# Gates spread by DMA and multiplied on GpSimd, softmax in the query banks, and a new order of the iteration

## The chip, the core and the metric

The kernel runs on one core of a Trainium2 chip. The metric is the device time of one execution in microseconds. Before the change the median of three runs is 323.88 us (322.04 to 323.96).

## What is computed

The input is 16 x 512 tokens of 128 features, f32. Each token is layer-normalised to `xn`, and then

- local attention: q, k, v = `xn @ w + b` with 16 heads of 8 features; each token attends to the 7 tokens around it (3 on each side, inside its own sequence); softmax over those 7; `attn @ v`, then `@ w_o + b_o`;
- a mixture of experts: logits `xn @ Wg.T + bg` over 8 experts, the two largest are taken and their softmax is the pair of gates; every expert has `h = gelu(xn @ W1[e].T)` (64 wide) and `2.0 * h @ W2[e].T`; the two chosen ones are summed with their gates.

The result is `x + attention + experts`.

## The kernel before

**Tiling.** The 8192 tokens lie as 128 partitions x 64 places: each partition holds 64 successive tokens, so that the 7 neighbours of a token are at neighbouring places of the same partition (plus a halo of 6 places). The 64 places are worked in 8 groups (`GROUPS`) of 8 places (`GROUP`), and a group in two halves of 4 places, so that a half is 128 x 512. All 8 experts' hidden values are computed for all tokens and multiplied by gates that are zero for the six that aren't chosen; the 512 hidden features are 4 chunks (`CHUNKS`) of 128, two experts each, so `hid` has 8 tiles of 128x512 in a group (4 chunks x 2 halves).

**Stages.** For a group n: GpSimd turns VectorE's statistics into scale and shift (`scale_group`), ScalarE normalises to `xn`, TensorE transposes (`transposes`), ScalarE and VectorE split the result into high and low parts (`x_hi`, `x_lo`), TensorE projects each place (`project`, three passes into the banks `rounds`, which are `front0`, `front1` and `chain1`), and ScalarE evicts v, k, q and the logits (`group_in`). VectorE picks the two experts in 12 dependent small steps (`choose`), ScalarE takes exponentials (`gate_exp`) and GpSimd normalises the gates (`weigh`, small dependent steps at L369, the last at L388). TensorE transposes the gates (`gates_T`, L1019) and multiplies them by a selection matrix (`gates_spread`, L1031), so that each bank `gbank` holds the gates of one chunk on all 128 partitions; VectorE multiplies `hid` by them into `hidg` (`gate_chunks`, L784). `experts_out` (L984) contracts `hidg` with W2 into `ybank`.

**Attention of a group t.** VectorE's `products` (L696) forms all q*k products of a half, 128x3584, into `prod0` or `prod1`. The sum over a head's 8 features is done on TensorE for the first half (`scores_T` L961, then `scores` L969, into the bank `chain0`) and on VectorE for the second (`scores` L707, into `chain1`). Then, for both halves, maximum (L726), subtraction into `sc` (L732), exponential on ScalarE (L518), sum (L740) and reciprocal (L744) on VectorE, normalisation on GpSimd (`probabilities`, L396), and attention weights times v on VectorE (`weighted`, L752, 128x3584, written over `prod`). TensorE sums over the window and transposes in one (`attention_out`, L1052, 28 transposes accumulated), ScalarE copies out, `project_out` (L1060) adds to `ybank`, ScalarE copies `ybank` out (L545) and GpSimd adds it to X (`result`, L360); SP stores each group from X.

**Order.** The order is written out by hand: each engine has a function `body(t)` that works group t's attention, group t+1's hidden layer and gates and group t+2's front (transposes, projection). An engine executes its own list strictly in order and waits for counters (`s_...`) of the others. `body` runs for t = 0, in a hardware loop for t = 1 to 4, and unrolled for 5, 6 and 7. VectorE's small steps of `choose` are filled with the next statistics (`fillers`). A buffer `prod0` is free for `products(t+1, 0)` when `attention_out(t, 0)` is done, `prod1` when `attention_out(t, 1)` is.

## Time and profile before

| | before |
|---|---|
| median of three runs | 323.88 us |
| the profiled execution | 321.77 us |
| its span, first to last instruction | 320.0 us |
| mean granted clock of TensorE | 0.989 |
| VectorE busy | 294.6 us (92%) |
| TensorE matmuls busy | 292.0 us (91%) |
| TensorE weight loads busy | 271.8 us (85%) |
| ScalarE busy | 173.2 us (54%) |
| GpSimd busy | 120.9 us (38%) |

The profiled execution's time holds the span and 1.8 us around it. Busy times of the weight loads overlap those of the matmuls. A granted clock of 1.00 means TensorE's 2.4 GHz, 0.50 its other level of 1.2 GHz. GpSimd's busy time includes time in which an issued instruction could not yet proceed.

### The profile page before, as it was taken

The numbers are of one execution on the slowest core, as the hardware profiler recorded it, in microseconds if no ns is written. First come the engines' busy times: TensorE is split into PE (matmuls) and PEld (weight loads), VectorE is DVE, ScalarE is ACT, GpSimd is POOL, SyncE is SP. The second block draws the span as 40 slices with busy tenths as digits, with TensorE's granted clock in tenths as the row PEclk, the third lists the DMA queues.
The fourth block names the chain that finished last, engine by engine and source line by source line (L and its number), as shares of the span: only waits on it lengthen the run. The fifth ranks groups of instructions, "written<-read, shape, count | busy, mean of one in ns | idle before, by whom it ended". The sixth has DMA issues, their size and how long they took to land.

```text
span 320.0 us, 6186 instructions
## 1 busy us (share of the span) xinstructions
PE 292.0 (91%) x2112; PEld 271.8 (85%) x2112; DVE 294.6 (92%) x400; ACT 173.2 (54%) x430; POOL 120.9 (38%) x198
## 2 busy tenths in 40 slices
PE   3789999799989998999989998999999998996966
PEld 3787799589978997899978997899989998796965
DVE  4867699999999999999999999999999999999994
ACT  1188764748556555748556545738565743721301
POOL 2757505501583029701582039601750066210120
PEclk9979999999999999999999999999999999999979
DMA  7645000000010000100010000100010001000101
GB/s 203 196 140 165 19 2 1 0 2 0 3 67 2 0 0 0 66 0 0 0 66 0 0 0 0 66 0 2 0 66 2 1 3 66 2 0 0 68 0 68
DMA packets 4270, 10.19 MB, mean 32 GB/s; under 512 B 606, under 2 KB 1884, under 8 KB 4252
## 3 DMA queue, kind: packets, MB, share of 16 engines
q1 hardware_dynamic: 2764, 8.78, 8.1%
q10 hardware_dynamic: 1488, 1.18, 1.3%
q8 instruction: 11, 0.18, 0.2%
q14 instruction: 7, 0.06, 0.1%
HBM read 5.76 MB, written 4.19 MB: 31 GB/s over the span
## 4 chain that ended last, share of the span: by engine, by line
PE 40%; DVE 25%; POOL 16%; issue 13%; DMA 2%; ACT 2%; DVEq 1%; POOLq 0%; SPq 0%; ACTq 0%
PE chain L1052 10%; PE ybank L984 8%; POOL g_w L369 8%; DVE prod L696 8%; PE front L1004 6%; PE gbank L1031 5%; POOL g_sum L369 4%; DVE hidg L784 3%; PE chain L1004 3%; DVE chain L707 2%; PE gbank L1019 2%; DVE g_dif L660 2%; PE front L927 2%; DMA prod<-in_x_dram 2%; PE front L910 2%
## 5 line engine op out<-in xcount | busy, mean ns | idle before, releaser
L752 DVE TENSOR_TENSOR prod<-sc,KV 128x3584 f32<-128x3584 f32 (+1 forms) x22 | 65.6, 3005 | 0.7 <-POOL sc L396 0.7
L696 DVE TENSOR_TENSOR prod<-KV 128x3584 f32<-128x3584 f32 (+1 forms) x16 | 63.2, 3953 | 1.3 <-ACT KV_end L479 1.2
L984 PEld LDWEIGHTS ybank<-w_sb,hidg 128*128 128x128 f32 x512 | 62.4, 192 | 2.0
L360 POOL TENSOR_TENSOR X<-X,oT_sb 128x512 f32 (+1 forms) x14 | 19.2, 1373 | 116.7 <-ACT oT_sb L545 116.7
L984 PE MATMUL ybank<-w_sb,hidg 128*128 128x128 f32 x512 | 63.0, 275 | 0.0
L1052 PE MATMUL chain<-const_sb,prod 128*128 128x128 f32 x448 | 53.1, 278 | 3.1 <-DVE prod L752 3.1
L1052 PEld LDWEIGHTS chain<-const_sb,prod 128*128 128x128 f32 x448 | 51.1, 144 | 3.8 <-DVE prod L752 3.3
L784 DVE TENSOR_TENSOR hidg<-hid,gbank 128x512 f32<-128x512 f32 x64 | 41.3, 683 | 6.2 <-PE gbank L1031 3.0
L369 POOL TENSOR_TENSOR g_w<-g_exp,g_sel 128x64 f32<-128x64 f32 x8 | 24.4, 3048 | 34.0 <-DVE g_sel L675 34.0
L961 PE MATMUL chain<-const_sb,prod 128*112 128x128 f32 x256 | 29.3, 273 | 2.7 <-DVE prod L696 2.7
L524 ACT ACTIVATE oT_sb<-chain 128x512 f32<-128x512 f32 x16 | 9.6, 599 | 40.6 <-PE chain L1052 40.5
L506 ACT ACTIVATE hid<-front 128x512 f32<-128x512 f32 x48 | 27.8, 597 | 6.7 <-PE front L1004 4.2
L707 DVE TENSOR_REDUCE chain<-prod 128x448 f32<-128x3584 f32 x8 | 31.2, 3895 | 0.2
L961 PEld LDWEIGHTS chain<-const_sb,prod 128*112 128x112 f32 x256 | 28.5, 174 | 2.9 <-DVE prod L696 2.9
L1031 PE MATMUL gbank<-gT,sel_r 128*128 128x512 f32 x64 | 23.6, 435 | 1.5 <-ACT gT L513 0.8
L513 ACT ACTIVATE gT<-gbank 16x512 fp32r<-16x512 f32 x16 | 8.5, 578 | 25.4 <-PE gbank L1019 25.4
L490 ACT ACTIVATE KV<-front 128x256 f32<-128x256 f32 (+1 forms) x48 | 18.4, 384 | 6.9 <-PE front L927 5.6
L1004 PE MATMUL front<-x_hi,w_lo 128*128 128x512 f32 x48 | 20.1, 419 | 0.6 <-ACT hid L506 0.6
L396 POOL TENSOR_TENSOR sc<-sc,srec 128x448 f32<-128x448 f32 x16 | 15.2, 972 | 14.2 <-DVE srec L744 14.2
L445 ACT ACTIVATE xn<-X,group_shift,group_rstd 128x128 f32 (+1 forms) x48 | 19.1, 483 | 0.0
L1004 PE MATMUL front<-x_hi,w_hi 128*128 128x512 f32 x48 | 19.0, 395 | 0.0
L1004 PE MATMUL front<-x_lo,w_hi 128*128 128x512 f32 x48 | 18.9, 394 | 0.0
(159 smaller groups left out, 592.2 us busy)
## 6 DMA issues: line engine op xcount, KB each, us to landing
X<-in_x_dram SPq DMA_DIRECT2D x8, 512.0 KB, 3.5
out_dram<-X SPq DMA_DIRECT2D x7, 512.0 KB, 2.6
out_dram<-X SPq DMA_DIRECT2D x2, 256.0 KB, 2.0
prod<-in_x_dram SPq DMA_DIRECT2D x2, 168.0 KB, 5.2
prod<-in_w_dram ACTq DMA_DIRECT2D x1, 256.0 KB, 5.1
w_sb<-in_w_dram ACTq DMA_DIRECT2D x1, 256.0 KB, 6.4
prod<-in_w_proj_dram ACTq DMA_DIRECT2D x1, 196.0 KB, 4.7
prod<-in_const_dram ACTq DMA_DIRECT2D x1, 160.0 KB, 5.3
```

The lines of the kernel that those rows point to most:

```text
L360: nc.gpsimd.tensor_tensor(xs, xs, y_sb[h][:].rearrange("p (j n) -> p j n", j=HALF), ALU.add).then_inc(s_res, 1)
L369: nc.gpsimd.tensor_tensor(out, in0, in1, alu).then_inc(s_weigh, 1)
L506: act.activation(hid[:, i, :], rounds[i % 3][:], ACT.Gelu).then_inc(s_hid, 1)
L696: nc.vector.tensor_tensor(spread(prod[h][:, 0, 0:1], [DIM, WINDOW], [WINDOW * DIM, HALF], [1, DIM]), spread(q, [0, WINDOW], [DIM, HALF], [ ...
L707: nc.vector.tensor_reduce(chain[1][:, 0:HALF * WH], spread(prod[1][:, 0, 0:1], [HEAD_DIM, HALF * WH], [1, HEAD_DIM]), AX, ALU.add).then_in ...
L752: last = nc.vector.tensor_tensor(spread(prod[h][:, 0, first * DIM:first * DIM + 1], [HD, WINDOW], [HEAD_DIM, pairs], [1, HEAD_DIM]), sprea ...
L784: nc.vector.tensor_tensor(hidg[:, i, :], hid[:, i, :], gbank[i % 2][:], ALU.mult).then_inc(s_hidg, 1)
L961: last = nc.tensor.matmul(chain[0][0:WH, j * P:(j + 1) * P], p, ident, is_transpose=True, start=d == 0, stop=d == HEAD_DIM - 1)
L984: last = nc.tensor.matmul(ybank[h][:, j * DIM:(j + 1) * DIM], hidg[:, h * CHUNKS + m, j * P:(j + 1) * P], w2_sb[:, m, :], start=False, sto ...
L1004: last = nc.tensor.matmul(rounds[i % 3][:], a[:, m * P:(m + 1) * P], b[:, h * HALF:(h + 1) * HALF, :], start=a is w1_lo, stop=a is w1_hi a ...
L1031: nc.tensor.matmul(gbank[i % 2][:], sel_r[:, m * P:(m + 1) * P], gT[:, h * HD:(h + 1) * HD], start=True, stop=True)\
L1052: last = nc.tensor.matmul(chain[h][:, j * P:(j + 1) * P], prod[h][:, k, j * DIM:(j + 1) * DIM], ident, is_transpose=True, start=k == 0, st ...
```

## The change

- The gates are no longer multiplied on VectorE into `hidg`. GpSimd multiplies `hid` in place (`gated`), and `experts_out` reads `hid`.
- The spreading matmuls, `sel_r` and `gbank` are gone. `gates` is one 128x128 tile in f32, transposed by one matmul instead of eight; ScalarE copies it to `gT` (64x128), SP stores that to DRAM and reads it back with four broadcasting DMAs (each 64 partitions x 4 chunks x 2 KB) into `spread_gates` (`spread_out`). The factor 2.0 is multiplied into W2 once, on ScalarE.
- The two banks that were `gbank` are now `qbank`: ScalarE copies q there (`q_in`), `products` reads q from PSUM, and scores, maximum, subtraction (in place) and the exponential's input are all in these banks.
- `x_hi` and `x_lo` have two buffers each. On TensorE `project(t+2)` comes after `scores(t)` and before `experts_out(t)`; `transposes(t+3)` end the iteration; `gates_T(t+1)` stands after the first four chunks of `hidden(t+1)` and before `attention_out(t, 0)`.
- GpSimd's order is gating, results, probabilities, `weigh(t+1)`, `scale_group(t+4)`. VectorE's is first product, `low_part(t+2)`, second product, scores, maxima and subtractions, `choose(t+1)`, sums and reciprocals, statistics of t+4, both weighted products.
- All loops over the groups are unrolled.

The diff, cut to its core:

```diff
-            with sp.Fori(0, GROUPS - 1) as n:
+            def spread_out(n):
+                sp.wait_ge(s_gT_sb, n + 1)
+                if past(n, 1):
+                    for h in range(2):
+                        sp.wait_ge(s_gates_in[h], 32 * n)
+                sp.dma_start(gates_dram.rearrange("e (j p) -> (e j) p", j=GROUP), gT[:])\
+                    .then_inc(s_gates_out, 16)
+                sp.wait_ge(s_gates_out, 16 * (n + 1))
+                if past(n, 1):
+                    sp.wait_ge(s_hidg, 2 * CHUNKS * n)
+                for h in range(2):
+                    for e in range(PER_CHUNK):
+                        src = bass.AP(gates_dram.tensor, e * GROUP * P + h * HD,
+                                      [[0, RANK], [PER_CHUNK * GROUP * P, CHUNKS], [1, HD]])
+                        sp.dma_start(spread_gates[e * RANK:(e + 1) * RANK, :, h * HD:(h + 1) * HD], src)\
+                            .then_inc(s_gates_in[h], 16)
+            def store(n):
                 sp.wait_ge(s_res, 2 * n + 2)
                 sp.dma_start(out_view[:, bass.ds(n * GROUP, GROUP), :],
                              X[:, bass.ds(n * GROUP, GROUP), :]).then_inc(s_store, 16)
+            for n in range(GROUPS):
+                if n >= 2:
+                    store(n - 2)
+                spread_out(n)
+            store(GROUPS - 2)
             for h in range(2):
                 rows = slice(PER - (2 - h) * HALF, PER - (1 - h) * HALF)
                 sp.wait_ge(s_res, 2 * (GROUPS - 1) + h + 1)
...
                 op(g_sum[:], g_sum[:], minus_one, ALU.pow)
                 if past(n, 1):
-                    pool.wait_ge(s_gT, 2 * n)
-                per_sum = spread(g_sum[:, 0:1], [1, GROUP], [0, EXPERTS])
-                op(gates[:, :, 0:EXPERTS], weight, per_sum, ALU.mult)
-                op(weight, weight, per_sum, ALU.mult)
-                nc.gpsimd.tensor_tensor(gates[:, :, EXPERTS:2 * EXPERTS], weight,
-                                        gates[:, :, 0:EXPERTS].bitcast(f32), ALU.subtract)\
+                    pool.wait_ge(s_gT, n)
+                nc.gpsimd.tensor_tensor(spread(gates[:, 0:1], [1, GROUP], [GROUP, EXPERTS]), weight,
+                                        spread(g_sum[:, 0:1], [1, GROUP], [0, EXPERTS]), ALU.mult)\
                     .then_inc(s_gate, 1)
                 assert step[0] == GATE_STEPS
...
+            def gated(n):
+                for i in range(2 * CHUNKS):
+                    h, m = i // CHUNKS, i % CHUNKS
+                    pool.wait_ge(s_hid, 2 * CHUNKS * n + i + 1)
+                    if m == 0:
+                        pool.wait_ge(s_gates_in[h], 32 * (n + 1))
+                    nc.gpsimd.tensor_tensor(hid[:, i, :], hid[:, i, :], spread_gates[:, m, h * HD:(h + 1) * HD],
+                                            ALU.mult).then_inc(s_hidg, 1)
...
             def body(t):
-                if active(t) and past(t, 1):
-                    result(t - 1, 0)
+                if active(t):
+                    gated(t)
+                    if past(t, 1):
+                        for h in range(2):
+                            result(t - 1, h)
+                    for h in range(2):
+                        probabilities(t, h)
                 if active(t + 1):
                     weigh(t + 1)
-                if active(t) and past(t, 1):
-                    result(t - 1, 1)
-                if active(t + 3):
-                    scale_group(t + 3)
-                if active(t):
-                    for h in range(2):
-                        probabilities(t, h)
+                if active(t + 4):
+                    scale_group(t + 4)
             scale_group(0)
             scale_and_shift(halo_rows, HALO, s_halo_rstd, 0, (s_halo_stat, 1), s_halo_norm)
             scale_group(1)
             scale_group(2)
             weigh(0)
-            body(0)
...
                 for i in chunks:
                     act.wait_ge(s_h, 2 * CHUNKS * n + i + 1)
-                    if past(n, 1):
-                        act.wait_ge(s_hidg, 2 * CHUNKS * (n - 1) + i + 1)
...
+                act.wait_ge(s_gT, n + 1)
                 if past(n, 1):
-                    act.wait_ge(s_gb, 2 * CHUNKS * n)
-                for h in range(2):
-                    act.wait_ge(s_gT, 2 * n + h + 1)
-                    act.activation(gT[0:2 * EXPERTS, h * HD:(h + 1) * HD],
-                                   gbank[h][0:2 * EXPERTS, :], ACT.Copy).then_inc(s_gT_sb, 1)
+                    act.wait_ge(s_gates_out, 16 * n)
+                act.activation(gT[:], chain[0][0:GW, 0:P], ACT.Copy).then_inc(s_gT_sb, 1)
+            def q_in(t, h):
+                act.wait_ge(s_qkv_sb, projected(t, GROUP - 1))
+                if past(t, 1):
+                    act.wait_ge(s_exp, 2 * (t - 1) + h + 1)
+                elif h == 0:
+                    act.wait_ge(s_halo_kv_sb, HALO)
+                else:
+                    act.wait_ge(s_prep, PREP_BV_IN)
+                act.activation(qbank[h][:].rearrange("p (j n) -> p j n", n=DIM),
+                               KV[:, bass.ds(t * GROUP + h * HALF, HALF), :], ACT.Copy).then_inc(s_q, 1)
             def exponentials(t, h):
                 act.wait_ge(s_dif, 2 * t + h + 1)
-                act.activation(sc[h][:], sc[h][:], ACT.Exp, scale=SCALE).then_inc(s_exp, 1)
+                if past(t, 1):
+                    act.wait_ge(s_pv, 2 * t + h - 1)
+                act.activation(spread(sc[h][:, 0, 0:1], [HEADS * WINDOW, HALF], [1, WINDOW], [WINDOW, HEADS]),
+                               spread(qbank[h][:, 0:1], [WH, HALF], [HEADS, WINDOW], [1, HEADS]),
+                               ACT.Exp, scale=SCALE).then_inc(s_exp, 1)
...
-            def body(t):
-                if active(t + 1):
-                    gate_exp(t + 1)
+            def body(t, odd):
                 if active(t) and past(t, 1):
                     attention_in(t - 1, 1)
+                if active(t + 2):
+                    transposed_in(t + 2, odd)
+                if active(t) and past(t, 1):
+                    output_in(t - 1, 0)
                 if active(t):
                     scores_in(t)
                     if past(t, 1):
                         output_in(t - 1, 1)
                 if active(t + 2):
-                    normalise(t + 2)
-                if active(t + 1):
-                    gates_in(t + 1)
+                    group_in(t + 2)
+                elif t + 2 == GROUPS:
+                    halo_end_in()
                 if active(t):
                     for h in range(2):
                         exponentials(t, h)
                 if active(t + 1):
-                    hidden(t + 1, range(2 * CHUNKS))
-                if active(t + 2):
-                    transposed_in(t + 2)
+                    gate_exp(t + 1)
+                    for h in range(2):
+                        q_in(t + 1, h)
+                if active(t + 3):
+                    normalise(t + 3)
+                if active(t + 1):
+                    hidden(t + 1, (0, 1, 2, 3))
+                    gates_in(t + 1)
+                    hidden(t + 1, (4, 5))
                 if active(t):
                     attention_in(t, 0)
-                if active(t + 2):
-                    group_in(t + 2)
-                elif t + 2 == GROUPS:
-                    halo_end_in()
-                if active(t) and active(t + 1):
-                    output_in(t, 0)
...
+            def choose(n):
...
@@ -691,26 +729,23 @@
                 if past(t, 1):
                     dve.wait_ge(s_oT, 2 * t + h - 1)
                 slot = t * GROUP + h * HALF
-                q = KV[:, bass.ds(slot, HALF), :]
+                dve.wait_ge(s_q, 2 * t + h + 1)
                 nc.vector.tensor_tensor(
                     spread(prod[h][:, 0, 0:1], [DIM, WINDOW], [WINDOW * DIM, HALF], [1, DIM]),
-                    spread(q, [0, WINDOW], [DIM, HALF], [1, DIM]),
+                    spread(qbank[h][:, 0:1], [0, WINDOW], [DIM, HALF], [1, DIM]),
                     spread(windows(K0, slot), [DIM, WINDOW], [DIM, HALF], [1, DIM]),
                     ALU.mult).then_inc(s_qk, 1)
...
                 nc.vector.tensor_tensor(
-                    spread(sc[h][:, 0, 0:1], [1, WINDOW], [HEADS * WINDOW, HALF], [WINDOW, HEADS]),
-                    spread(chain[h][:, 0:1], [HEADS, WINDOW], [WH, HALF], [1, HEADS]),
-                    spread(smax[h][:, 0:1], [0, WINDOW], [HEADS, HALF], [1, HEADS]),
+                    spread(qbank[h][:, 0:1], [WH, HALF], [HEADS, WINDOW], [1, HEADS]),
+                    spread(qbank[h][:, 0:1], [WH, HALF], [HEADS, WINDOW], [1, HEADS]),
+                    spread(smax[h][:, 0:1], [HEADS, HALF], [0, WINDOW], [1, HEADS]),
                     ALU.subtract).then_inc(s_dif, 1)
...
-            def body(t):
+            def body(t, odd):
                 if active(t) and past(t, 1):
                     products(t, 0)
-                rest = fillers(t)
-                if active(t + 1):
-                    choose(t + 1, lambda: next(rest, None))
-                for _ in rest:
-                    pass
-                if active(t) and past(t, 1):
-                    products(t, 1)
+                if active(t + 2):
+                    low_part(t + 2, odd)
                 if active(t):
+                    if past(t, 1):
+                        products(t, 1)
                     scores(t)
                     for h in range(2):
                         maximum(t, h)
-                    for h in range(2):
                         less_maximum(t, h)
+                if active(t + 1):
+                    choose(t + 1)
+                if active(t):
                     for h in range(2):
                         total(t, h)
+                        inverse(t, h)
+                if active(t + 4):
+                    statistics(t + 4)
+                if active(t):
                     for h in range(2):
-                        inverse(t, h)
-                if active(t + 1):
-                    gate(t + 1, 0)
-                if active(t):
-                    weighted(t, 0, parts=1 if active(t + 1) else LAST_PARTS)
-                if active(t + 1):
-                    gate(t + 1, 1)
-                    gate(t + 1, 2)
-                if active(t + 2):
-                    low_part(t + 2)
-                if active(t):
-                    weighted(t, 1, parts=1 if active(t + 1) else LAST_PARTS)
-                if active(t + 1):
-                    gate(t + 1, 3)
+                        weighted(t, h, parts=1 if active(t + 1) else LAST_PARTS)
             prep = [0]
...
             def gates_T(n):
                 pe.wait_ge(s_gate, n + 1)
                 if past(n, 1):
-                    pe.wait_ge(s_hidg, 2 * CHUNKS * n)
+                    pe.wait_ge(s_scT_sb, n)
                 else:
                     pe.wait_ge(s_halo_kv_sb, HALO)
-                    pe.wait_ge(s_prep, PREP_BV_IN)
-                for h in range(2):
-                    for j in range(HALF):
-                        last = nc.tensor.transpose(gbank[h][0:2 * EXPERTS, j * P:(j + 1) * P],
-                                                   gates[:, h * HALF + j, :].bitcast(f32), ident)
-                    last.then_inc(s_gT, 1)
...
-                if h == 1:
-                    if active(t + 2):
-                        pe.wait_ge(s_qkv_sb, projected(t + 2, GROUP - 3))
-                    elif active(t + 1):
-                        pe.wait_ge(s_hid, 2 * CHUNKS * (t + 2) - 2)
...
-            def body(t):
-                u, v = t + 1, t + 2
+            def body(t, odd):
+                u, v, w = t + 1, t + 2, t + 3
                 if active(t):
                     if past(t, 1):
                         attention_out(t - 1, 1)
+                        project_out(t - 1, 0)
                         scores_T(t)
                         project_out(t - 1, 1)
+                    scores(t)
+                if active(v):
+                    project(v, odd)
+                if active(t):
+                    for h in range(2):
+                        experts_out(t, h)
                 if active(u):
-                    hidden(u, (0, 1))
-                if active(t):
-                    scores(t)
-                    experts_out(t, 0, (0, 1, 2))
-                if active(u) and past(t, 1):
+                    hidden(u, 1 - odd, (0, 1, 2, 3))
                     gates_T(u)
-                if active(t):
-                    experts_out(t, 0, (3,))
-                    experts_out(t, 1, (0, 1))
-                if not past(t, 1):
-                    gates_T(u)
-                if active(u):
-                    gates_spread(u, 0)
-                    hidden(u, (2,))
-                if active(t):
-                    experts_out(t, 1, (2,))
-                if active(u):
-                    hidden(u, (3, 4))
-                    gates_spread(u, 1)
-                    hidden(u, (5, 6, 7))
-                if active(t):
-                    experts_out(t, 1, (3,))
-                if active(v):
-                    transposes(v)
-                if active(u):
-                    gates_spread(u, 2)
+                    hidden(u, 1 - odd, (4, 5))
                 if active(t):
                     attention_out(t, 0)
                 if active(u):
-                    gates_spread(u, 3)
-                if active(v):
-                    project(v, range(GROUP))
-                if active(t) and active(u):
-                    project_out(t, 0)
+                    hidden(u, 1 - odd, (6, 7))
+                if active(w):
+                    transposes(w)
             pe.wait_ge(s_const, 16)
...
```

## Rows read from the trace of the kernel before

**Rows 1.** The page's first part: busy time, share of the span, instructions.

```profile
PE 292.0 (91%) x2112; PEld 271.8 (85%) x2112; DVE 294.6 (92%) x400; ACT 173.2 (54%) x430; POOL 120.9 (38%) x198
```

**Rows 2.** Busy time by stretch: from:to, length, engines, granted clock, DMA share, GB/s.

```profile
182.30:218.00 35.70, 34.30 (x256) 32.13 (x255) 34.86 (x44) 21.63 (x55) 15.26 (x23) 1.00 0.04 15
```

**Rows 3.** Groups of instructions by form: count, busy us, mean ns, idle before.

```profile
L784 DVE TENSOR_TENSOR hidg<-hid,gbank 128x512 f32<-128x512 f32 x64 | 41.3, 683 | 6.2 <-PE gbank L1031 3.0 <-ACT hid L506 2.9
...
L1031 PE MATMUL gbank<-gT,sel_r 128*128 128x512 f32 x64 | 23.6, 435 | 1.5 <-ACT gT L513 0.8 <-DVE hidg L784 0.2
...
L360 POOL TENSOR_TENSOR X<-X,oT_sb 128x512 f32 x8 | 10.7, 1339 | 64.2 <-ACT oT_sb L545 64.2
...
L1019 PE MATMUL gbank<-const_sb,gates 128*16 128x128 f32 x64 | 8.3, 273 | 7.5 <-POOL gates L388 7.5
```

**Rows 4.** VectorE's instructions in order of time: start, duration, instruction.

```profile
22.93 1.63 DVE L608 BATCH_NORM_STATS2 group_st<-X 128x6 f32<-128x128 f32 x8
...
26.43 0.22 DVE L664 SCALAR_TENSOR_TENSOR g_tmp<-g_dif,const_sb 128x64 f32<-128x64 f32 x1
...
28.73 0.23 DVE L675 TENSOR_TENSOR g_sel<-g_sel 128x64 f32<-128x64 f32 x1
...
62.42 3.88 DVE L752 TENSOR_TENSOR prod<-sc,KV 128x3584 f32<-128x3584 f32 x1
...
154.84 3.89 DVE L696 TENSOR_TENSOR prod<-KV 128x3584 f32 x1
158.77 3.90 DVE L707 TENSOR_REDUCE chain<-prod 128x448 f32<-128x3584 f32 x1
...
163.63 1.80 DVE L732 TENSOR_TENSOR sc<-chain,smax 128x448 f32<-128x448 f32 x2
...
166.61 0.95 DVE L744 RECIPROCAL srec<-ssum 128x64 f32<-128x64 f32 x2
...
169.19 4.46 DVE L752 TENSOR_TENSOR prod<-sc,KV 128x3584 f32<-128x3584 f32 x1
...
286.23 8.73 DVE L696 TENSOR_TENSOR prod<-KV 128x3584 f32<-128x3584 f32 x2
```

**Rows 5.** GpSimd's instructions in order of time.

```profile
154.90 4.02 POOL L369 TENSOR_TENSOR g_w<-g_exp,g_sel 128x64 f32<-128x64 f32 x1 [3.27 <-DVE g_sel L675]
...
159.61 0.20 POOL L369 TENSOR_TENSOR g_sum<-g_tree 128x8 f32<-128x8 f32 x1
159.90 1.64 POOL L369 TENSOR_TENSOR g_sum<-g_sum,const_sb 128x8 f32<-128x8 f32 x1
161.70 0.29 POOL L369 TENSOR_TENSOR gates<-g_w,g_sum 128x64 fp32r<-128x64 f32 x1 [0.16 <-POOL g_sum L369]
...
163.95 0.21 POOL L319 TENSOR_TENSOR group_mean<-group_st 128x8 f32<-128x8 f32 x1
...
168.01 1.90 POOL L396 TENSOR_TENSOR sc<-sc,srec 128x448 f32<-128x448 f32 x2
```

**Rows 6.** TensorE: the chain of waits (two chunks of hidden), then its instructions in order.

```profile
168.82 1.40 PE front L1004 x6
...
175.24 3.22 PE L1052 MATMUL chain<-const_sb,prod 128*128 128x128 f32 x28
...
306.96 8.00 PE L1052 MATMUL chain<-const_sb,prod 128*128 128x128 f32 x56 [3.08 <-DVE prod L752]
```

**Rows 7.** Busy time by stretch, columns as in rows 2.

```profile
4.00:6.00 2.00, 0.91 (x4) 0.91 (x5) 1.17 (x6) 0.33 (x1) 0.00 (x0) 1.00 1.08 317
...
305.00:309.00 4.00, 2.04 (x11) 2.04 (x12) 3.94 (x4) 0.00 (x0) 0.96 (x2) 0.79 0.00 0
309.00:313.00 4.00, 4.00 (x31) 4.00 (x30) 4.00 (x5) 0.60 (x1) 0.00 (x0) 0.78 0.00 0
```

**Rows 8.** The page's DMA issues: count, size, median us to landing.

```profile
out_dram<-X SPq DMA_DIRECT2D x2, 256.0 KB, 2.0
```

**Rows 9.** ScalarE's instructions in order of time.

```profile
48.12 3.18 ACT L445 ACTIVATE xn<-X,group_shift,group_rstd 128x128 f32<-128x128 f32 x8
```

261 lines of the change are left out of this document (110 added, 151 removed).

## The prediction

> **What bounds the kernel now.** I read the busy line of the page first [rows 1]: VectorE is busy 92% of the span, TensorE 91%, ScalarE 54%, GpSimd 38%. Then the busy time of one iteration, cut from the start of one first product to the start of the next [rows 2]: of 35.70 us VectorE works 34.86 and TensorE 34.30, so both are full and neither gain is worth anything without the other. Then the costs of what the change touches [rows 3], and last the order of single instructions on VectorE, GpSimd and TensorE [rows 4 to 6], because the change moves work onto GpSimd and what GpSimd does depends on VectorE.
>
> What the reader should see in rows 4 and 5 is one pair. GpSimd's first gate operation (`g_w`, 128x64) is issued at 154.90, 0.06 us behind VectorE's product L696, and lasts 4.02 us, though another GpSimd operation of the same shape takes 0.29 (at 161.70). It ends at 158.92, L696 at 158.73. L696 reads both operands from SBUF. The other direction stands there too: GpSimd's two probabilities run from 168.01 to 169.91, and the weighted product L752, issued at 169.19, lasts 4.46 us, where the one at 62.42 with an idle GpSimd lasts 3.88. So a VectorE instruction with two SBUF operands and a GpSimd instruction exclude each other, for the whole of the one that came first. Beside VectorE's subtraction, which has one operand in PSUM (163.63 to 165.43), GpSimd's short operations keep their 0.2 us (163.95).
>
> **The change, part by part.**
> *Removed.* VectorE loses eight `hidg` products per iteration: 41.3/64 = 0.645, times 8 = 5.2 us [rows 3]. TensorE loses eight spreading matmuls (23.6/64 x 8 = 2.95 us) and seven of eight gate transposes (8.3/64 x 7 = 0.9) [rows 3]. By busy time TensorE would need 35.7 - 3.9 = 31.8 us per iteration, VectorE 30.5 plus the gaps below.
> *Added on GpSimd.* Eight products of 128x512, each like the addition to X at 1.34 [rows 3], say 1.25 back to back: 10 us. Now it is busy 15.3 us per iteration [rows 2], of which 3.7 is the lock of `g_w`: 21.5 us in all, so it isn't full.
> *VectorE's order.* `products` now reads q from PSUM: 3.85 us, as before (bounds 3.8 to 4.5: `hidg`, with its gates in PSUM, takes 0.645 per 512 elements [rows 3], 4.5 for 3584 with its fixed part counted seven times), and by the rows above it no longer locks GpSimd. `choose` has lost its fillers: from 26.43 to 28.73 nine steps take 2.30, so twelve take 3.1 us; statistics 1.6 for eight [rows 4]. Subtraction in place in PSUM: 0.5 to 0.9 each. Softmax on VectorE took 5.0 us (from 162.57, the end of the scores L707, to 167.56, the end of the reciprocals) and I keep 5.0: cheaper subtractions, more waits between dependent steps.
> *ScalarE.* Two copies of q (1.2 us), one gate copy instead of two, for an engine that is 54% busy: nothing; cover would have to vanish by 10 us first. The exponentials come after `group_in`, but behind `choose` in time: nothing.
> *SP.* `spread_out` sits before the store of the previous group; that queue has 5 more issues and waits for the gates, and only stores are behind it. At the start all X loads are ahead of it. No cost.
> *Unrolled loops.* Iterations 0, 5, 6 and 7 are outside the loop already: no cost.
>
> *The moved wait, which decides.* GpSimd's order is now gating, results, probabilities, then `weigh(t+1)`; and `gates_T(t+1)` stands on TensorE ahead of `attention_out(t,0)`, which frees `prod0` for the next iteration's first product. Let I be the end of the second reciprocal.
> - second probability: I to I+1.0 (1.90 for two [rows 5]).
> - VectorE meanwhile does statistics, 1.6 us, and starts `weighted(t,0)` at I+1.6, holding the port 3.85 us, then `weighted(t,1)` for another 3.85. Both read sc and KV from SBUF. W, the end of the second, is I+9.5, with 0.2 us for one GpSimd operation let in between them.
> - `weigh` has six dependent operations, four short ones of 0.2 to 0.3 us, the power of 1.64 and a last one of 0.3, with 0.08 between [rows 5]: 3.3 us from I+1.0. Two are done at I+1.65. The third is caught by the first product, and comes through between the two; the others are caught by the second. After W there remain 0.2 + 1.64 + 0.3 and gaps: gates ready at G = W+2.4.
> - TensorE stands at `gates_T` until G. Behind it: two chunks of hidden (1.40), then 28 transposes (3.22) [rows 6], transfers 0.4: the next first product may start at G+5.1, if the clock holds.
> - The clock: ahead of the transposes at 306.96 TensorE was idle for 3.08 us [rows 6]. Over the 8 us from 305 on the granted clock averages 0.79 and 0.78 [rows 7], a mix of its 2.4 and 1.2 GHz levels: (0.21 + 0.22) x 4 = 1.7 us of clock lost in the work behind that gap. Here the gap is some 6 us each time, so I take 1.7 on the path behind G; bound 0, for it is one instance.
> So VectorE idles 2.4 + 6.8 = 9.2 us between W and the next iteration.
>
> *The period.* From the first product's start D: product 3.8, x_lo 1.2, then the second product, which waits for `attention_out(t-1,1)` behind hidden and transposes (1.4 + 0.9 + 3.2 after D: D+5.6); ends D+9.4; scores 3.85; max, subtract, `choose`, sums and reciprocals 5.0 + 3.1: I = D+21.4. W = D+30.9, G = D+33.3, next D = D+40.1. Before: 35.7.
> *Is gating in time?* Gates out: 0.3 + 0.3 on TensorE and ScalarE, DMA of 32 KB 2.0 (the 256 KB store takes 2.0 [rows 8]); then 2 MB in. At 317 GB/s, the rate between 4 and 6 us [rows 7], 1 MB takes 3.3 plus 2: half 0 at G+8, half 1 at G+11.3; eight products end at G+18, results G+20.5. `choose` starts at D+15.9 = G+22.7 and `experts_out` is behind that. Just hidden.
>
> *The ends.* Start: VectorE's eight gatings and waits for the spread banks go, but `low_part(2)` now stands ahead of the first scores and waits for group 2's normalisation. That starts at 48.12 now [rows 9] and can start at about 42.5, when group 1's projections no longer leave gaps for four pairs of spreading matmuls (an estimate); then 3.2 on ScalarE, 1.0 of transposes, 1.1 of copies and 0.7: x_lo ready at 48.7. Scores 3.85, softmax with the mask 5.6, `choose` 3.1: I = 61.3, W = 70.8, first D (t=1) at 80.0. End: from the last iteration's first product (286.23 [rows 4]) to 320.0 it was 33.8 us; there is no `weigh` in it and its parts stay: 33.7.
> Sum: 80.0 + 6 x 40.1 + 33.7 = 354.3 us of span; 1.8 lie around the span (321.77 against 320.0): **356.1**. The profiled execution was 2.1 below the median of the runs, 0.6%: no correction for that; I say 356.
>
> **A rule of the skill.** No row shows a GpSimd operation caught by L752, only by L696, and L752 caught by GpSimd. The Trainium skill, SBUF — State Buffer, "Who interferes with whom", states that a VectorE instruction with two SBUF inputs and a GpSimd instruction that reads SBUF block each other, the second to issue waiting for the whole first. By that rule the sum is the one above; were the rows' second direction all there is, it would be the first rival's.
>
> **Rivals.**
> *1. The weights slip through (faster).* If the weighted products don't hold off GpSimd's short operations, `weigh` ends at I+4.3, before TensorE reaches `gates_T`, and nothing stalls: the period is TensorE's 31.8 plus some 0.7 of waits, and the first D comes at 72. 72 + 6 x 32.5 + 33.7 + 1.8 = **302.5**. For it: the only direct rows are L696's. Against: L752 reads two SBUF tensors just as L696 does and is itself held off. It decides from the point where `weigh` ends 3 us or more before W: then the period is at most (320 - 33.7 - 80)/6 = 34.4, break-even.
> *2. GpSimd late as well (slower still).* If 2 MB come at half that rate or 128x512 products cost 1.5, gating and results run into `choose`, each of whose two-operand steps can be held for one GpSimd product (1.25): two or three of them, 2.5 us, period 42.7: 80 + 6 x 42.7 + 33.7 + 1.8 = **372**. Against it: 2 us of slack in the sum above.
> The Trainium skill, SBUF — State Buffer, "The DMA port swizzle", gives 196 GB/s for a transfer of 1 MiB to 64 partitions, the form of these four transfers. By it the second half lands at about G+15 and the results end at G+22.5, which leaves no slack; no row here has such a transfer alone.
> *3. The stall is there but smaller (little change).* No clock loss, and the weights' tail after W partly earlier: period 35 to 36: about 326. Nothing supports both at once.
>
> **How the numbers follow.** Forecast 0.72, rival 1 0.15, rival 2 0.08, rival 3 0.05. The forecast's own bounds: without the clock loss and with cheap subtractions a period of 37.5 (340 us); with dear q reads and a late second product 41.5 (364). The range holds the forecast and most of rivals 2 and 3's sides: 332 to 371. A measurement of this kernel can tell about 1% from no change. Faster 0.15, same 0.04, slower 0.81.
>
> **What would show it.** In the changed kernel's trace: `g_w`'s followers in `weigh` (third or fourth operation) lasting near 3.8 us beside L752's successor; a TensorE gap of some 6 us ahead of the gate transpose, put down to GpSimd's `gates`; VectorE idle about 9 us before each first product, put down to TensorE's transposes; granted clock near 0.9 per iteration; a period near 40. It is wrong if the period is near 32 with `weigh` at 3.3 us, or if the gap stands ahead of `experts_out` (DMA or gating late) instead.

## The result and the profile after

The changed kernel takes 405.74 us (median of four runs, 404.32 to 407.32) against 323.79 for the kernel before: a ratio of 1.257, 95% interval 1.252 to 1.262. The direction was forecast, the size was not: 356 us with a range up to 371.

The profiled execution of the changed kernel has a span of 404.0 us. Its page, busy time of each engine first, then the slices of TensorE's clock and the costliest groups (count, busy us, mean ns, idle before and what ended it):

```profile
PE 300.7 (74%) x1992; PEld 274.4 (68%) x1992; DVE 252.8 (63%) x333; ACT 178.4 (44%) x439; POOL 220.4 (55%) x246
...
PEclk9799978779898896969969599796998979968999
...
L423 POOL TENSOR_TENSOR hid<-hid,spread_gates 128x512 f32<-128x512 f32 x64 | 79.5, 1278 | 66.7 <-DMA spread_gates<-gates_dram 66.7
L733 DVE TENSOR_TENSOR prod<-qbank,KV 128x3584 f32<-128x3584 f32 x16 | 62.2, 3888 | 73.7 <-PE chain L1036 70.0
...
L388 POOL TENSOR_TENSOR g_tree<-g_w 128x32 f32<-128x32 f32 x8 | 42.8, 5345 | 0.6
L1017 PE MATMUL chain<-const_sb,gates 128*128 128x128 f32 x8 | 3.6, 450 | 49.6 <-POOL gates L404 49.6
...
L775 DVE TENSOR_REDUCE ssum<-sc 128x64 f32<-128x448 f32 x16 | 9.5, 593 | 33.9 <-ACT sc L553 33.9
```

Against [rows 1], VectorE's work fell from 294.6 to 252.8 us, as it should, and neither VectorE nor TensorE is full any more: 63% and 74%. The time is in waits, and the last column names them. VectorE's products of q and k wait 70.0 us for TensorE's transposes; the gate transpose waits 49.6 us for GpSimd's gates; a GpSimd operation of 128x32 lasts 5.3 us on average, 42.8 in all (0.25 once, 7.79 four times, 3.78 three times); and the sum of the exponentials waits 33.9 us for ScalarE. The first three are one chain, the one forecast. The fourth is one that the prediction did not have.

One iteration on VectorE, from first product to first product, in order of time (start, duration, instruction, idle before and what ended it):

```profile
185.48 3.89 DVE L733 TENSOR_TENSOR prod<-qbank,KV 128x3584 f32<-128x3584 f32 x1 [9.07 <-PE chain L1036]
192.39 1.29 DVE L668 TENSOR_TENSOR x_lo<-front,x_hi 128x512 fp32r<-128x512 f32 x2 [3.02 <-ACT x_hi L485]
193.60 3.88 DVE L733 TENSOR_TENSOR prod<-qbank,KV 128x3584 f32<-128x3584 f32 x1
...
213.32 0.62 DVE L775 TENSOR_REDUCE ssum<-sc 128x64 f32<-128x448 f32 x1 [6.58 <-ACT sc L553]
...
215.04 0.55 DVE L779 RECIPROCAL srec<-ssum 128x64 f32<-128x64 f32 x1
...
217.01 7.67 DVE L787 TENSOR_TENSOR prod<-sc,KV 128x3584 f32<-128x3584 f32 x2
235.18 3.89 DVE L733 TENSOR_TENSOR prod<-qbank,KV 128x3584 f32<-128x3584 f32 x1 [10.50 <-PE chain L1036]
```

The period here is 49.7 us where [rows 2] had 35.7. VectorE stands still three times in it: 3.02 us ahead of x_lo, 6.58 ahead of the sums, 10.50 ahead of the next iteration. GpSimd and TensorE in the same iteration:

```profile
217.00 7.79 POOL L388 TENSOR_TENSOR g_tree<-g_w 128x32 f32<-128x32 f32 x1
224.87 0.22 POOL L388 TENSOR_TENSOR g_tree<-g_tree 128x16 f32<-128x16 f32 x1
225.16 0.20 POOL L388 TENSOR_TENSOR g_sum<-g_tree 128x8 f32<-128x8 f32 x1
225.44 1.65 POOL L388 TENSOR_TENSOR g_sum<-g_sum,const_sb 128x8 f32<-128x8 f32 x1
227.16 0.31 POOL L404 TENSOR_TENSOR gates<-g_w,g_sum 128x64 f32<-128x64 f32 x1
```

```profile
227.53 0.47 PE L1017 MATMUL chain<-const_sb,gates 128*128 128x128 f32 x1 [6.33 <-POOL gates L404]
...
230.36 4.78 PE L1036 MATMUL chain<-const_sb,prod 128*128 128x128 f32 x28
```

This is the forecast chain, place by place, but for one slot: `g_tree` is issued at 217.00, within 0.01 us of the first of the two weighted products (217.01 to 224.68), and comes through only behind both, at 224.8, where the prediction let one operation in between them. The power and the last step follow. TensorE, idle for 6.33 us at the gate transpose, does hidden and then 28 transposes in 4.78 us instead of 3.22 [rows 6]: its granted clock was 1.00 ahead of the gap (217.0 to 220.8), 0.50 from 227.5 to 231.5 and 0.72 from 231.5 to 235.2. Only then may VectorE begin.

It is so in the iterations 0 to 3. In the iterations 4, 5 and 6, which have no statistics of t+4 ahead of the products, it is the second probability that the first product catches. VectorE has to wait for it between the two products, and `g_tree` is then caught by the second product alone. From VectorE, then GpSimd, of iteration 4:

```profile
269.22 3.99 DVE L787 TENSOR_TENSOR prod<-sc,KV 128x3584 f32<-128x3584 f32 x1 [0.87 <-POOL sc L412]
```

```profile
269.54 3.78 POOL L388 TENSOR_TENSOR g_tree<-g_w 128x32 f32<-128x32 f32 x1
```

The wait ahead of the next first product is 10.13 us there, as long as in the iterations before.

And ScalarE around the eviction of the logits, the wait that was not forecast, with TensorE's projection beside it:

```profile
197.91 0.27 ACT L515 ACTIVATE KV<-front 128x128 f32<-128x128 f32 x1
204.20 0.18 ACT L519 ACTIVATE logit<-front 128x8 f32<-128x8 f32 x1 [6.02 <-DVE g_dif L698]
...
210.81 0.18 ACT L519 ACTIVATE logit<-front 128x8 f32<-128x8 f32 x1
211.01 1.28 ACT L553 ACT_TABLE_LOAD   x1
212.30 1.81 ACT L553 ACTIVATE sc<-qbank 128x448 f32<-128x448 f32 x2
```

```profile
204.43 0.59 PE L916 MATMUL front<-bias_r,ones_r 128*128 128x264 f32 x1 [5.51 <-ACT logit L519]
```

ScalarE evicts group t+2's first logits and must wait 6.02 us until VectorE's `choose(t+1)` has read the one logit buffer (`g_dif`, 203.94). That wait stands in the code before and after (`group_in`, the wait on `s_top` at j == 0). Before, `choose(t+1)` came right behind the first product, and `group_in(t+2)` at the end of the iteration. In the new order `group_in(t+2)` comes early and `choose(t+1)` late, so the wait is in force each time that there is a group t+2, and behind it stand the other seven evictions, a table load and the exponentials, for which VectorE then waits in turn.

### The profile page after: what moved, and what is told of

It reads as the page before. It is cut to its first block, busy times and chain, and to the rows that moved or that the text cites. A ratio compares the mean times of both kernels' runs of the same rounds, so it can differ in the third digit from the quotient of the medians.

```text
span 404.0 us, 5357 instructions
## 1 busy us (share of the span) xinstructions
PE 300.7 (74%) x1992; PEld 274.4 (68%) x1992; DVE 252.8 (63%) x333; ACT 178.4 (44%) x439; POOL 220.4 (55%) x246
## 4 chain that ended last, share of the span: by engine, by line
PE 34%; POOL 25%; DVE 24%; ACT 8%; DMA 4%; issue 4%; SPq 0%; POOLq 0%; ACTq 0%
PE chain L1036 13%; POOL g_tree L388 11%; PE front L919 7%; DVE qbank L742 7%; POOL sc L412 6%; DVE prod L733 6%; PE front L1004 4%; POOL g_sum L388 3%; POOL hid L423 2%; DVE x_lo L668 2%; PE front L916 2%; PE chain L919 2%; ACT L553 2%; PE chain L1004 2%; PE front L902 2%
## 5 line engine op out<-in xcount | busy, mean ns | idle before, releaser
L423 POOL TENSOR_TENSOR hid<-hid,spread_gates 128x512 f32<-128x512 f32 x64 | 79.5, 1278 | 66.7 <-DMA spread_gates<-gates_dram 66.7
L733 DVE TENSOR_TENSOR prod<-qbank,KV 128x3584 f32<-128x3584 f32 x16 | 62.2, 3888 | 73.7 <-PE chain L1036 70.0
L787 DVE TENSOR_TENSOR prod<-sc,KV 128x3584 f32<-128x3584 f32 (+1 forms) x22 | 63.2, 2913 | 4.1 <-POOL sc L412 4.0
L412 POOL TENSOR_TENSOR sc<-sc,srec 128x448 f32<-128x448 f32 x16 | 26.5, 1662 | 68.0 <-DVE srec L779 67.4
L982 PEld LDWEIGHTS ybank<-w_sb,hid 128*128 128x128 f32 x512 | 59.7, 192 | 0.7
L982 PE MATMUL ybank<-w_sb,hid 128*128 128x128 f32 x512 | 59.7, 275 | 0.0
L916 PE MATMUL front<-bias_r,ones_r 128*128 128x264 f32 x48 | 18.2, 380 | 35.9 <-ACT logit L519 32.9
L388 POOL TENSOR_TENSOR g_tree<-g_w 128x32 f32<-128x32 f32 x8 | 42.8, 5345 | 0.6
L1017 PE MATMUL chain<-const_sb,gates 128*128 128x128 f32 x8 | 3.6, 450 | 49.6 <-POOL gates L404 49.6
L916 PEld LDWEIGHTS front<-bias_r,ones_r 128*128 128x128 f32 x48 | 11.7, 244 | 38.3 <-ACT logit L519 34.8
L742 DVE TENSOR_REDUCE qbank<-prod 128x448 f32<-128x3584 f32 x8 | 31.1, 3894 | 0.2
L775 DVE TENSOR_REDUCE ssum<-sc 128x64 f32<-128x448 f32 x16 | 9.5, 593 | 33.9 <-ACT sc L553 33.9
L513 ACT ACTIVATE KV<-front 128x256 f32<-128x256 f32 x48 | 18.4, 384 | 16.8 <-PE front L919 16.0
```

What stands on the lines that cost most here:

```text
L388: nc.gpsimd.tensor_tensor(out, in0, in1, alu).then_inc(s_weigh, 1)
L412: nc.gpsimd.tensor_tensor(sc[h][:], sc[h][:], spread(srec[h][:, 0:1], [1, HW], [0, WINDOW]), ALU.mult).then_inc(s_prob, 1)
L423: nc.gpsimd.tensor_tensor(hid[:, i, :], hid[:, i, :], spread_gates[:, m, h * HD:(h + 1) * HD], ALU.mult).then_inc(s_hidg, 1)
L733: nc.vector.tensor_tensor(spread(prod[h][:, 0, 0:1], [DIM, WINDOW], [WINDOW * DIM, HALF], [1, DIM]), spread(qbank[h][:, 0:1], [0, WINDOW], ...
L742: nc.vector.tensor_reduce(qbank[1][:, 0:HALF * WH], spread(prod[1][:, 0, 0:1], [HEAD_DIM, HALF * WH], [1, HEAD_DIM]), AX, ALU.add).then_in ...
L787: last = nc.vector.tensor_tensor(spread(prod[h][:, 0, first * DIM:first * DIM + 1], [HD, WINDOW], [HEAD_DIM, pairs], [1, HEAD_DIM]), sprea ...
```

## The experiments

All are single edits of the changed kernel or sums of them. Theory A: three waits add up, namely the weights caught by the weighted products, the logit buffer, and x_lo behind the attention's copy. Theory B: the spread of the gates and GpSimd's gating set the period (the page's 66.7 us of GpSimd waiting for the DMA speak for it). A gain in us is the difference of two medians; the kernel before had medians from 321.7 to 323.8 us beside the different runs, so such a difference is good to about 2 us.

**Two logit buffers.**

```diff
-        logit = sb("logit", [P, GROUP, EXPERTS])
+        logit = [sb(f"logit{b}", [P, GROUP, EXPERTS]) for b in range(2)]
...
-                    if j == 0 and past(n, 1):
-                        act.wait_ge(s_top, TOP_STEPS * (n - 1) + 2)
+                    if j == 0 and past(n, 2):
+                        act.wait_ge(s_top, TOP_STEPS * (n - 2) + 2)
```

> One change to the changed kernel: two buffers for the logits, so that the evictions of group t+2 no longer wait for the second step of choose(t+1). Theory A (three waits add up: GpSimd's weights caught by the weighted products, the logits' buffer, x_lo behind the copy of the attention): in the changed kernel VectorE waits 6.6 us per iteration for the exponentials, which stand behind group_in on ScalarE; that wait goes, the period in iterations 1 to 5 falls from 48.7 to about 42, the start by 3.5: about 368 us. Theory B (the late spread of the gates and GpSimd's gating set the period): nothing or at most 1 to 2 us per iteration, 395 or more. The lock on g_tree (7.8 us) stays by both.

Measured: 369.58 us, ratio to the kernel before 1.148 (1.142 to 1.153). 36 us of the 82 that the change costs hang on that one buffer, 256 bytes in each partition. The sum no longer waits, and the period is 42.0 (168.63 to 210.62). From this kernel's VectorE in order of time:

```profile
168.63 3.89 DVE L733 TENSOR_TENSOR prod<-qbank,KV 128x3584 f32<-128x3584 f32 x1 [10.43 <-PE chain L1036]
...
189.81 0.61 DVE L775 TENSOR_REDUCE ssum<-sc 128x64 f32<-128x448 f32 x1
...
210.62 3.89 DVE L733 TENSOR_TENSOR prod<-qbank,KV 128x3584 f32<-128x3584 f32 x1 [9.45 <-PE chain L1036]
```

**The weights ahead of the probabilities, on GpSimd.**

```diff
-                    for h in range(2):
-                        probabilities(t, h)
                 if active(t + 1):
                     weigh(t + 1)
+                if active(t):
+                    for h in range(2):
+                        probabilities(t, h)
```

> One change to the changed kernel: GpSimd does weigh(t+1) before the two probabilities of group t. Theory A: weigh runs while VectorE only sums and takes reciprocals, none of its operations is caught by a weighted product, so g_tree lasts 0.25 instead of 7.8 us; TensorE no longer waits at the gate transpose (6 us each time) and keeps its clock; the next first product starts 8 to 9 us earlier, the probabilities 1.5 later. About 345 us (340 to 352), period near 41. Theory B: gates earlier by 9 us also make the spread earlier, so it expects the same sign but the wait of GpSimd for the spread (66.7 us in all) shorter and now ahead of the end; the two are told apart by the quarter spread.

Measured: 351.54 us, ratio 1.092 (1.079 to 1.105): 54 us less. `g_tree` is back at 0.25 us, and VectorE starts its first product with no wait in the iterations shown. From this kernel's GpSimd, then its VectorE:

```profile
227.76 0.25 POOL L388 TENSOR_TENSOR g_tree<-g_w 128x32 f32<-128x32 f32 x1
```

```profile
199.16 3.88 DVE L734 TENSOR_TENSOR prod<-qbank,KV 128x3584 f32<-128x3584 f32 x1
...
240.03 3.88 DVE L734 TENSOR_TENSOR prod<-qbank,KV 128x3584 f32<-128x3584 f32 x1
```

**One wait more: the weighted products held until the weights are done.**

```diff
+                if active(t + 1):
+                    dve.wait_ge(s_gate, t + 2)
                 if active(t):
                     for h in range(2):
                         weighted(t, h, parts=1 if active(t + 1) else LAST_PARTS)
```

> One wait more than in the changed kernel: VectorE holds the first weighted product until weigh(t+1) is done (GpSimd's order as it is). If the lock between VectorE's two-operand product and GpSimd is the cause, a kernel with one more wait is faster: weigh takes 3.3 us instead of 10.8, the weighted products end 3 us later, TensorE's stall goes, the period falls by about 7: 352 us (345 to 360). If the lock is not the cause, it is slower by 3 us per iteration: 425.

Measured: 353.16 us, ratio 1.097 (1.087 to 1.107), so 53 us less by adding a wait. Nothing in the order of GpSimd or TensorE differs from the changed kernel; only the two instructions no longer meet. VectorE waits 2.89 us for the gates and saves 10.5 at the end. This settles the lock as the cause of the first chain. From its GpSimd and its VectorE, in order of time:

```profile
192.21 0.25 POOL L388 TENSOR_TENSOR g_tree<-g_w 128x32 f32<-128x32 f32 x1
```

```profile
195.18 7.71 DVE L787 TENSOR_TENSOR prod<-sc,KV 128x3584 f32<-128x3584 f32 x2 [2.89 <-POOL gates L404]
202.81 3.88 DVE L733 TENSOR_TENSOR prod<-qbank,KV 128x3584 f32<-128x3584 f32 x1
```

**A quarter of the spread.** Each DMA brings one chunk instead of four (`[PER_CHUNK * GROUP * P, 1]` in the source pattern, `spread_gates[..., 0:1, ...]` as target), and `gated` uses chunk 0 for all four.

> The changed kernel with a quarter of the spread: each of the four DMAs brings one chunk of 128 KB instead of four, and the gating uses that chunk four times (the outputs of the other chunks' experts are left out). Theory A: the gates land some 6 us earlier, GpSimd's wait for them shrinks by that, but nothing else: 404 to 400 us, since choose and experts_out start behind the gating in any case. Theory B: the period falls with the spread by 4 us or more: 375 or less.

Measured: 403.16 us, ratio 1.252 (1.245 to 1.260), the same as the changed kernel's 1.257 (1.252 to 1.262). The mean of five periods is 48.5 us, as in the changed kernel. GpSimd's wait for the spread fell by 35.0 us, from 66.7 to 31.7, and 27.2 of them turned up in another idle place. Theory B falls, and with it the reading that the longest wait of an engine is the one that costs.

```profile
POOL hid L423 <- DMA spread_gates<-gates_dram: 31.7, 7, 6.7
POOL sc L412 <- DVE srec L779: 94.6, 9, 16.3
```

(The view of waits of this kernel: who waited for whom, us in total, times, longest. In the changed kernel the second line has 67.4.)

**x_hi ahead of the attention's copy, on ScalarE.** `transposed_in(t + 2, odd)` is moved above `attention_in(t - 1, 1)`.

> One change to the changed kernel: ScalarE copies the transposed activations (x_hi) ahead of the attention of group t-1, so that x_lo no longer waits for attention_out(t-1,1) and its copy (3.0 us per iteration). Theory A: the third small wait; the second product then waits for attention_out itself, so 2.3 us per iteration come back: 404 - 14 = 390 us. If x_lo is not on the path: 404.

Measured: 391.54 us, ratio 1.212 (1.201 to 1.223): 14 us less, as worked out. From this kernel's VectorE in order of time: x_lo starts right behind the first product, and the second product at D+5.8 instead of D+8.1.

```profile
181.05 3.89 DVE L733 TENSOR_TENSOR prod<-qbank,KV 128x3584 f32<-128x3584 f32 x1 [10.14 <-PE chain L1036]
184.85 1.28 DVE L668 TENSOR_TENSOR x_lo<-front,x_hi 128x512 fp32r<-128x512 f32 x2
186.84 3.89 DVE L733 TENSOR_TENSOR prod<-qbank,KV 128x3584 f32<-128x3584 f32 x1 [0.71 <-PE chain L1036]
```

**Both large waits away** (the first two edits together).

> Two logit buffers and weigh ahead of the probabilities together. If the two waits are separate and simply add, the 34 us of the one and the 52 us of the other both come back: 404 - 34 - 52 = 318 us, period near 34. If one hides behind the other (weigh needs the gates' exponential, which stands behind the same evictions) less or more than the sum: below 310 where weigh then also runs ahead, above 330 where GpSimd's gating now reaches into choose.

Measured: 315.39 us, ratio 0.976 (0.970 to 0.983). The two gains simply add, within what the medians can tell: 36.2 + 54.2 = 90.4, and 405.7 - 315.4 = 90.3 (by the ratios, 0.109 + 0.165 = 0.274 against 0.281). The period is 33.8 (145.02 to 178.81). With this the changed kernel is faster than the one before, by 1.7 to 3.0%; whether it is by 2%, the interval leaves open.

**All three edits.**

> All three edits: two logit buffers, weigh ahead of the probabilities, x_hi ahead of the attention's copy. Theory A: nothing but TensorE's and VectorE's own work is left, period 32.5 to 33.5, 305 us (300 to 312), faster than the kernel before the change (322) by 5%: then the idea of the change was sound and its order was not. If the lock between GpSimd's gating and VectorE's small steps takes the place of the three waits: 320 to 330.

Measured: 309.15 us, ratio 0.960 (0.952 to 0.967), 4% below the kernel before and 24% below the changed one. The third edit gives 6 us here, not the 14 it gave alone. The second product starts 2.3 us earlier than with two edits (D+5.5 against D+7.8) and waits 0.41 us for TensorE's transposes. `choose` then comes so early that GpSimd is still adding the results (155.13 to 157.64), and two of its steps last 0.55 and 1.20 us where they take 0.22 or 0.23 with two edits: 1.3 us of the 2.3 are lost there, and 0.8 are left in the period. From its page and its VectorE:

```profile
PE 274.0 (89%) x1992; PEld 252.6 (82%) x1992; DVE 266.7 (87%) x333; ACT 180.0 (59%) x439; POOL 199.1 (65%) x246
```

```profile
140.12 3.88 DVE L734 TENSOR_TENSOR prod<-qbank,KV 128x3584 f32<-128x3584 f32 x1
...
145.60 3.89 DVE L734 TENSOR_TENSOR prod<-qbank,KV 128x3584 f32<-128x3584 f32 x1 [0.41 <-PE chain L1037]
...
155.96 0.55 DVE L699 TENSOR_TENSOR g_dif<-logit,g_top 128x64 f32<-128x64 f32 x1
156.54 1.20 DVE L703 SCALAR_TENSOR_TENSOR g_tmp<-g_dif,const_sb 128x64 f32<-128x64 f32 x1
...
164.74 8.46 DVE L788 TENSOR_TENSOR prod<-sc,KV 128x3584 f32<-128x3584 f32 x2 [1.00 <-POOL sc L412]
173.12 3.88 DVE L734 TENSOR_TENSOR prod<-qbank,KV 128x3584 f32<-128x3584 f32 x1
```

The period is 33.0 here, and 33.3 as the mean of five. Beside the two weighted products GpSimd had short operations of `scale_group` at hand, of 0.2 us when nothing holds them:

```profile
165.60 3.86 POOL L338 TENSOR_TENSOR group_mean<-group_st 128x8 f32<-128x8 f32 x1
169.42 3.85 POOL L338 TENSOR_TENSOR group_dif<-group_st 128x8 f32<-128x8 f32 x1
```

The first is issued 0.86 us behind the start of the first product (164.74) and comes through between the two products, the second behind the second. So the slot that `g_tree` did not get exists here.

**All three edits and a quarter of the spread.**

> The three edits and a quarter of the spread (one chunk of 128 KB per DMA, used four times; the other chunks' gates are left out). With the three waits gone, this says whether the spread sets the period: equal to the three edits alone (within 1%) if it is hidden, 3 us or more per iteration less if the gates now arrive last.

Measured: 306.24 us, ratio 0.948 (0.940 to 0.956), beside 0.960 (0.952 to 0.967). The medians differ by 0.9% and the intervals overlap: the spread is hidden there too, or nearly.

**The gate transpose behind what frees `prod0`**, on TensorE (and its copy behind the attention's on ScalarE, with the waits that belong to the two).

```diff
-                    hidden(u, 1 - odd, (0, 1, 2, 3))
-                    gates_T(u)
-                    hidden(u, 1 - odd, (4, 5))
+                    hidden(u, 1 - odd, (0, 1, 2, 3, 4, 5))
                 if active(t):
                     attention_out(t, 0)
                 if active(u):
                     hidden(u, 1 - odd, (6, 7))
+                    pe.wait_ge(s_oT_sb, 2 * t + 1)
+                    gates_T(u)
```

> The changed kernel with the gate transpose moved on TensorE behind attention_out(t,0) and the last chunks of hidden (and its copy on ScalarE behind the attention's). GpSimd's order and the lock stay. If the lock costs time only through TensorE's place in line (what stands behind the transpose frees prod0), the next first product starts right behind the second weighted one, 9 to 10 us earlier per iteration; of that some 2 us go again, since attention_out(t,1) now waits behind the transpose and the gating reaches into choose. Period 41 to 42, about 352 us, with g_tree still at 7.8 us. If the late gates themselves decide (experts_out or the gating next), 385 or more.

Measured: 361.85 us, ratio 1.123 (1.113 to 1.133): 44 us less, ten short of the expectation. The lock is untouched (`g_tree` 7.80 us in the iteration shown), but VectorE's wait ahead of the first product is 0.98 instead of 10.5, and the period shown is 40.6 (159.21 to 199.78). So most of what the lock costs, it costs by TensorE's place in line. The expectation fell short at the end, in iterations 6 and 7, where TensorE now waits for the gating (7.4 and 5.3 us).

**The weighted products in four instructions each.** `parts=LAST_PARTS` in every iteration, 128x896 each, without the signal behind each part.

> The changed kernel with each weighted product in every iteration cut into four instructions of 128x896 (0.95 us each), back to back. It asks whether GpSimd gets the port between two instructions of VectorE. In the changed kernel its operation came through only behind both products (7.8 us), where the prediction let one in between. Theory C (the port stays with VectorE while the next two-operand instruction stands ready): g_tree still lasts 7.8 to 8.4 us, time 404 to 408. Theory D (the port is given up between any two instructions, and the prediction's miss had another reason): one GpSimd operation per 0.95 us, g_tree at most 1 us, weigh done before the last parts: 365 to 385.

Measured: 400.20 us, ratio 1.242 (1.233 to 1.252), 1.2% below the changed kernel by the two ratios, with intervals that all but touch. There are eight VectorE instructions with seven boundaries between them. In the iterations 0 to 3 GpSimd's operation, issued within 0.01 us of the first, is let through only behind the last (its GpSimd and its VectorE, in order of time):

```profile
216.31 8.20 POOL L388 TENSOR_TENSOR g_tree<-g_w 128x32 f32<-128x32 f32 x1
```

```profile
216.31 8.09 DVE L787 TENSOR_TENSOR prod<-sc,KV 128x896 f32<-128x896 f32 x8
```

In the iterations 4, 5 and 6 of the same run it is not so. There one GpSimd operation after the other comes through, about one for each part, though the parts stand back to back just the same:

```profile
266.06 1.17 POOL L388 TENSOR_TENSOR g_w<-g_exp,g_sel 128x64 f32<-128x64 f32 x1
267.31 0.98 POOL L388 TENSOR_TENSOR g_tree<-g_w 128x32 f32<-128x32 f32 x1
268.37 0.94 POOL L388 TENSOR_TENSOR g_tree<-g_tree 128x16 f32<-128x16 f32 x1
```

```profile
264.18 9.09 DVE L787 TENSOR_TENSOR prod<-sc,KV 128x896 f32<-128x896 f32 x8
```

The gates are early by that, and the waits ahead of the next first products are 6.65, 7.70 and 7.49 us, where the changed kernel has 10.13, 10.03 and 8.95: part of the 1.2% comes from that. Another 2.7 of the 6.0 us between the two profiled spans lie ahead of the first product, where the two kernels are the same. So the run bears out neither theory by itself: the sign of C stands in four iterations, the sign of D in three. In the traces named here every operation held for a whole row of products was issued within 0.01 us of the first of them, and those let in at the next boundary were issued while a product was running. Whether that is what decides, no run tests.

## Why the prediction was wrong

- **The chain that decides: right but for one slot.** From I, the end of the second reciprocal (215.59), W was forecast at I+9.5 and is at I+9.1 (224.68); the gates at I+11.9, measured I+11.9 (227.47). Behind G the next first product was forecast at +6.8 with the clock loss and came at +7.7 here, +6.3 in the iteration before. VectorE's idle time there was 9.2 by the sum and 9.0 to 10.5 by the trace. The slot for one GpSimd operation between the two products was not given to `g_tree` in the iterations 0 to 3. So G is at W+2.8 and not W+2.4, and the sum of I+11.9 came out right because W was 0.4 us early, by luck. The slot exists, as all three edits show.
- **The rule of the skill on the lock.** The trace agrees with the Trainium skill, SBUF — State Buffer, "Who interferes with whom": `g_tree` is caught by L787, which no row before had shown for that product, and the held products (353 us) show that this is the cause. In one thing the measurement differs from waiting for the first to finish: `g_tree` waited 7.79 us, for two products of 3.8, and the measurement decides. Rival 1 hung on the opposite and falls as a mechanism. Its price would have been wrong too: with the weights ahead of the probabilities, so that nothing catches them, the kernel takes 351.5 us, not 302.5. The two waits below are missing in it as well, and with all three away it is 309.
- **The step that failed: "The exponentials come after `group_in`, but behind `choose` in time: nothing."** It costed ScalarE by its busy share, took `group_in` to be over before `choose` is, and did not ask what `group_in` itself waits for. It waits for `choose(t+1)`, by a buffer that the diff does not touch, and the change reversed the order of the two. So the term "5.0 + 3.1" for max to reciprocals was 6.1 us short: from the end of the scores (201.41) to I it took 14.2 us, of which VectorE idled 6.58. The exponentials started at 212.30, 8.1 us after the end of `choose`'s second step, behind eight evictions. Four of these came 1.2 us apart, where those of group 1, around 42 us, are 0.66 apart: TensorE had idled 5.51 us at the projection and its clock was down (the 264-column matmul takes 0.42 against 0.28). Two buffers gave 36 us.
- **The term "x_lo 1.2" missed a wait.** Its input `x_hi` stands on ScalarE behind the copy that waits for `attention_out(t-1,1)`. That is the same 5.6 us that the prediction charged to the second product, and then x_lo and its own time come on top: the second product starts at D+8.1, 2.5 us later than summed. Moving one call gave 14 us.
- **The sum, with these in.** I was at D+30.1 instead of D+21.4. First product of iteration 1 at 88.7 (forecast 80.0): x_lo was ready at 50.9 and not 48.7 (a figure whose own terms add up to 48.5), and from the scores to I it took 14.6 us, by the same wait, and not 8.7. Then five periods of 48.5 (40.1); iteration 6, 38.7 (40.1); the end 34.1 (33.7). Iteration 6 has no `group_in`, but no x_lo and no projection either, so it is no proof of the forecast period; with two logit buffers a period is 42.0. 8.7 + 5 x 8.4 - 1.4 + 0.4 = 49.7 us, the whole miss of 404.0 against 354.3.
- **"Is gating in time?": just right in its answer, wrong in its numbers.** The gating began at G+12.1 instead of G+8, and the results ended at G+24.5 (203.69) instead of G+20.5, 0.01 us ahead of `choose` (203.70). In the trace with the weights first the two halves start 5.4 us apart (204.51 and 209.91, the second with a wait of 0.40 for the DMA): 1 MB in 5.4 us, 194 GB/s, where I had taken 317. Here the trace agrees with the figure of the Trainium skill, SBUF — State Buffer, "The DMA port swizzle" (196 GB/s for 1 MiB to 64 partitions; here it is two transfers of 512 KB, to 64 partitions each), which I had set aside in the sum. It cost nothing in this iteration because the late x_lo had moved `choose` to D+18.2 from D+15.9. Rival 2, in which this lateness is the cause, is excluded by the quarter spread; its mechanism, steps of `choose` held beside GpSimd, is what takes 1.3 us in the iteration shown of the kernel with all three edits.
- **Removed work: right for VectorE, too much for TensorE.** VectorE lost 41.8 us of busy time (5.2 x 8 = 41.6 summed), the q reads from PSUM cost 3.89 us each (3.85), 128x512 on GpSimd 1.28 (1.25), unrolling nothing that shows. TensorE was to lose 3.9 us per iteration; in the kernel with all three edits it is busy 32.1 us of a period, against 34.3 in [rows 2], so it lost 2.2. The sum's 31.8 is near 32.1 by luck, since it took the 3.9 from the period of 35.7 and not from the busy time. The period of 32.5 that rival 1 gave for a kernel without stalls is nearly what all three edits reach, 33.0 to 33.6.

## What to carry to other kernels

When an order is changed, list for every moved step the waits that it already had, those on untouched buffers above all, and place both ends of each in the new order; a wait that never bound before can be the largest after. An engine's busy share says nothing of what a queued instruction waits for: here ScalarE was 44% busy and cost 36 us. If a chain of short GpSimd operations must run beside VectorE work with two SBUF operands, put it where VectorE does one-operand work, or hold VectorE for it; the held kernel was 53 us faster for one more wait. And read more than one iteration: a mean of 5.3 us can be 7.79 in four and 3.78 in three.

## What the runs showed of the hardware

- A short GpSimd operation beside VectorE instructions with two SBUF operands that stand back to back has two fates in these traces. Issued within 0.01 us of the first, it waited for two of 3.8 us (7.79) and for all eight of 1 us (8.20). Issued while one was running, it came through at the next boundary: behind the product of 3.9 us with all three edits (3.86) and with the products held (3.88), behind a part of 1 us (0.98, 0.94). What decides between them was not tested.
- The holding goes both ways: two steps of `choose` that take 0.22 or 0.23 us took 0.55 and 1.20 beside GpSimd's operations of 1.25 us.
- The prediction's clock loss behind a long gap came out about as the one instance in [rows 7] had it. From the view of busy time by stretch of the changed kernel (granted clock third from the end), around G = 179.2:

```profile
176.00:180.00 4.00, 0.74 (x3) 0.65 (x4) 0.41 (x1) 0.23 (x1) 3.58 (x9) 0.50 0.00 0
180.00:184.00 4.00, 4.00 (x23) 3.41 (x22) 0.00 (x0) 1.24 (x3) 2.79 (x7) 0.71 0.13 41
```

  From G to 184 that is 0.8 x 0.50 + 4 x 0.29 = 1.6 us of clock, against 1.7. Over the whole span the clock's mean is 0.877, where it was 0.989.
- Two waits taken away one at a time and together gave 36.2, 54.2 and 90.3 us: two waits at different places of one iteration's chain, whose costs here simply added, though both kinds sit in lists that the same engines share.
